# One static order of a fused attention and expert kernel replaced by another: the same events of its streams, merged differently

**Profile.** The page is one execution under the profiler, slowest core; times in us unless marked ns, Lnnn a source line. Parts: engine busy times, 40 slices in busy tenths (PEclk is TensorE's granted clock), DMA queues, the critical chain, the costliest instruction groups (busy, mean ns, idle before and its releaser), DMA issues.

```text
span 651.1 us, 12482 instructions
## 1 busy us (share of the span) xinstructions
PE 561.9 (86%) x4424; PEld 367.3 (56%) x4424; DVE 452.6 (70%) x1774; ACT 364.5 (56%) x579; POOL 155.2 (24%) x298
## 2 busy tenths in 40 slices
PE   3356477689997999999999899998999899999997
PEld 2232023445574547756568554865467455766987
DVE  3799857944998499666995689766896649821321
ACT  3222554487364854667538765487536773487443
POOL 4130231134120512223213222224211320133100
PEclk9986589688999899988999999999999899999999
DMA  6730600015003500044000530026000250000000
GB/s 223 195 82 13 186 23 2 5 50 163 2 2 109 140 1 3 6 141 104 1 2 8 178 66 1 6 72 173 1 3 6 90 138 2 6 20 2 1 17 17
DMA packets 29404, 36.76 MB, mean 56 GB/s; under 512 B 3482, under 2 KB 25166, under 8 KB 29006
## 3 DMA queue, kind: packets, MB, share of 16 engines
q1 hardware_dynamic: 29054, 35.43, 19.4%
q10 hardware_dynamic: 288, 0.52, 0.2%
HBM read 20.82 MB, written 15.38 MB: 56 GB/s over the span
## 4 chain that ended last, share of the span: by engine, by line
PE 48%; DVE 34%; ACT 11%; issue 5%; POOL 1%; DMA 1%; DVEq 0%; ACTq 0%; POOLq 0%
DVE junk L1033 18%; PE accum_y L883 11%; PE work L762 8%; ACT pT L603 6%; PE score L867 4%; PE work L707 4%; DVE rope_b L1011 3%; PE work L708 3%; PE work L709 3%; PE work L716 3%; PE work L699 3%; PE score L856 2%; PE work L752 2%; PE work L694 2%; DVE rope_a L1008 1%
## 5 line engine op out<-in xcount | busy, mean ns | idle before, releaser
L1033 DVE CUSTOM_DVE_ANT_0 junk<-score,mask_q 128x384 bf16<-128x384 f32 (+3 forms) x512 | 217.0, 486 | 25.2 <-PE score L856 24.2
L603 ACT ACTIVATE pT<-score 128x1024 f32<-128x1024 f32 x160 | 157.1, 1028 | 19.7 <-PE score L867 19.1
L514 POOL TENSOR_SCALAR_AFFINE_SELECT pT<-pT 128x256 f32<-128x256 f32 (+1 forms) x224 | 96.8, 448 | 243.3 <-ACT pT L603 240.9
L883 PE MATMUL accum_y<-w,hid 128*128 128x128 f32 x1024 | 142.1, 284 | 2.6 <-ACT hid L677 2.6
L883 PEld LDWEIGHTS accum_y<-w,hid 128*128 128x128 f32 x1024 | 131.9, 196 | 17.2 <-issue 7.2
L677 ACT ACTIVATE hid<-work,b 128x512 f32<-128x512 f32 x128 | 87.1, 690 | 73.3 <-PE work L709 72.8
L867 PE MATMUL score<-qs,ks 64*128 64x512 bf16 (+3 forms) x512 | 59.2, 316 | 23.6 <-ACT pT L603 17.9
L856 PE MATMUL score<-ks,qs 64*128 64x384 bf16 (+3 forms) x512 | 61.4, 321 | 20.9 <-DVE row_max L1033 15.7
L762 PE MATMUL work<-pT,v 128*32 128x512 f32 (+3 forms) x1024 | 77.1, 442 | 0.2 <-POOL pT L514 0.2
L707 PE MATMUL work<-xe,w 128*128 128x512 f32 x128 | 64.2, 502 | 5.6 <-DVE rope_b L1011 5.4
L867 PEld LDWEIGHTS score<-qs,ks 64*128 64x128 bf16 x512 | 18.1, 96 | 64.2 <-ACT pT L603 26.8
(11 more groups left out here) (154 smaller groups left out, 713.4 us busy)
## 6 DMA issues: line engine op xcount, KB each, us to landing
qs<-q_stack_d SPq DMA_DIRECT2D x32, 256.0 KB, 4.2
ks<-k_stack_d SPq DMA_DIRECT2D x32, 192.0 KB, 4.3
q_stack_d<-parts SPq DMA_DIRECT2D x8, 384.0 KB, 2.6
k_stack_d<-parts SPq DMA_DIRECT2D x8, 384.0 KB, 3.8
q_stack_d<-parts SPq DMA_DIRECT2D x8, 256.0 KB, 2.2
k_stack_d<-parts SPq DMA_DIRECT2D x8, 256.0 KB, 2.4
x_item<-in_x SPq DMA_DIRECT2D x4, 256.0 KB, 9.2
w<-in_W2T SPq DMA_DIRECT2D x1, 1024.0 KB
```

The source lines that it names most:

```text
L514: ins = pool.affine_select(out=tile, in_=tile, compare_op=ALU.is_ge, fill=0.0, base=0, pattern=[[0, tile.shape[1]], [1, P]], channel_multi ...
L603: nc.scalar.activation(dst, src, ACT.Exp, scale=SCALE).then_inc(sc_free[i].sem, 1)
L883: last = pe.matmul(accum_y[:, t * P:(t + 1) * P], hid[:, c % 4, t * P:(t + 1) * P], w2[:, c, :], start=False, stop=(c == NCH - 1 and t == ...
L1033: ins = V_.tensor_tensor_reduce(junk[:, i, spare:spare + cols], SC[i][:, j, to:to + cols], mask_q[:, T - cols:T], 1.0, -3e38, ALU.add, ALU ...
```

**Starting point.**

| what | before |
| --- | --- |
| median of 3 runs | 648.86 us (648.43 to 650.95) |
| the profiled execution, and its span | 652.89 us, 651.1 us |
| TensorE busy | 561.9 us, 86% |
| VectorE busy | 452.6 us, 70% |
| ScalarE busy | 364.5 us, 56% |
| GpSimd busy | 155.2 us, 24% |
| mean granted TensorE clock | 0.939 |
| the chain that ended last, by engine | PE 48%, DVE 34%, ACT 11%, issue 5% |
| its largest lines | DVE maxima L1033 18%, PE expert output L883 11%, PE weighted sum L762 8%, ACT exponential L603 6%, DVE rope L1011 3% |

**Computes.**

```python
def block(x):                       # _L0_ffn_ref
    x = x + mla_attention(rmsnorm(x, norm1_w), ...)   # 16 heads, causal, softmax, rope
    x = x + moe(rmsnorm(x, norm2_w), ...)             # top-1 of 4 experts, hidden 512
    return x

def middle(x):                      # _L0_attn_ref
    sim = einsum('bil,bjl->bij', x, x) / max(norm_i * norm_j, 1e-8)
    return einsum('bij,bjl->bil', softmax(sim), x) + x

x = x + 0.5 * block(layernorm(x))
x = x + middle(layernorm(x))
x = x + 0.5 * block(layernorm(x))

def apply_rope(x):                  # on q and on k
    ...
    return concatenate([x1 * cos - x2 * sin, x1 * sin + x2 * cos], axis=-1)
```

**Patch.** Only the string `MERGE` differs. It holds the same number of events of each stream; no instruction is added, removed or given another shape. The tally in the description of the change is the reckoning with which the string was made, and is no part of the kernel. The letters of the streams are told above; 0 and 1 are two setup events. Counted by position, with ten `f` to the front of each of items 0 to 3, 24 `m` of item 0 and 21 `s` of each item: before, rope of item 1's `K` comes after 16 `m` of item 0, and item 1's `m` begin after 10 `s` of item 0; after, rope of item 1's `K` comes after all 24 `m` of item 0, and item 1's first `m` comes after all 21 `s` of item 0.

```diff
--- before.py
+++ after.py
@@ -124,16 +124,16 @@
 STREAMS = "fmspoce"
 
 MERGE = """
-ff0fffffffffs1fmmfmmmmmmmmmfmmfmfmmfffssmmmfsmssmssfmssmmmmpsmsmspsspsmmspsspsmsmpmmpmmspmmcccmmmmcf
-mmmcmfccofoeffsseessfeessffcsspsecfsspeefeesspssepssemsemmpmmecsemsepmmpmmpeemmcecefmmeeecfmmsmcfemf
-meemmeecffemeccfoeeeeefffoesseseesccssesssffeeesmpsmffpmsfffssffffsmffmmpmmpffsmpsmfssesfpemmpmmpeec
-mmceeceefcmmsemmeecfemmfeefeeefffcceesseessceesoefffeoeesspssceepssceesmfeemmpmfsesmeffmmfpffsseemmp
-msfpsmceesmemsfffemmpmmpeemmffcfemcmcffefmeeceeefccesfessoefsscfeeefsoffeesspcffssfpeeeesseeefssceee
-fmmpmmffeesmemmfffsspfmfsfemmpmsffsmemsfpecmmpfmepmmcsccmmffmeeeecmeeeeffcceeofsscefcssfeeessfffeeps
-soefffepsseeecsseefsseeffemmeefmmefmsemmpfssffsscfffpmspmmpefmmffpmepmmcfcfcfemmeeeeefmmsmfmeecmfeef
-eeecssessocescscfffosspeessffeeepssecesspssepsmpmsemmespmmeemmeemscemmpmepmmcecmmceeesmmeemmcmeeemec
-eeceeeccosseeessoeesseesseesspsseepsspssceepsspsseeeppcepeeceeceeeeceeceeceeeocceeeeecoeeeeceeeeeeee
-eeeceeeeeeeeeeeeeeee
+ff0ffffffffsf1fmmmmmmmmmfmmfmmmmmmmsmssfmmmmfssmsfssffsspssfssfppsspssspsmpmmpmpmmccfmmsmmfcmmmmmmmm
+mmmcfmfcoccffssfoeefsseecssesecssfpssefeepsspssepemmpmsepssesemscemmpmmpsmmcecfmmeeememcfmemmefmfmee
+mcmeecmfeefcofeeecsseefssefeoesfseeesspsscpesfmemmeesmesscffemspsfmpemmpmmffeeemsfffsmfsfscpfefmmpmm
+eepfmmcecfcmmmsfeecemeeeffceeefccsseofsseffeesseeffssoefepsscpffeesseeeessffpssceeffesmfpsfsfffmsffm
+mpmmppmmpffeefcmmffmmeeceefmmesccemmeeemfmcemmmefeccmeeofeffeessfccsseefefssoeeesfecesspesspefessfpm
+meeefmmpeeffsmcfssffsffsmpsspffmmeffefmmeeemmpmmpfffceecfmmseeemfmmefcmefmcfmffeecceeeeosscfsseefoee
+ssceecssfeesspsfmemseffsmpesmemmfpsmemmffsfssfpmmpmecfsmpfesmffffmmpmmpeemmcemfcfmeceeecsffeceefosse
+ecfsseeffssfeefssfpsseesscsopfpsspecsseesspsmemmeemmepemmpmmeemmeecmmpeeemmeemmemsccmmmeeeeemceeeece
+ecsseccsseccssoeeesspssoeepsseeesspsseeepsspssceeeppeepecceeceeeceeeeceeceeeecceeeoeecoeeeeeceeeeeee
+ceeeeeeeeeeeeeeeeeee
 """
 
 
```

**After the run.** New time over old: 0.9858, so faster.

The new order takes 641.18 us (638.95 to 642.74) against 649.9 us (648.43 to 652.85) for the old one beside it: a ratio of 0.9858, 95% interval 0.9809 to 0.9906. The profiled execution took 642.74 us, its span is 641.0 us. TensorE is busy 559.2 us (561.9 before), VectorE 454.6 us, ScalarE 361.9 us.

A forecast was written before the change was run, and what follows sets the result against it. TensorE was taken to bound the kernel, busy 561.9 of 651 us, with VectorE setting the early pace. 648.9 us less 4 at the start and 1 in the steady part gave about 644 us, within 633 to 659.

The forecast's parts named there:

- Only idle time can move: Whole kernel: no instruction changes, so only idle time moves; TensorE idles 89 us of 651, 30 us between 40 and 120.
- The 4 us of gain at the start: Before item 0's experts: its maxima run ahead of item 1's rope, outputs up to 8.3 us earlier, net 4 us gained.
- 4 given back: At the start: item 1's maxima wait for item 0's scores, VectorE has little but rope during exponentials; loss 4 us.
- The 1 us of gain in the steady part: From 120 us on: rope placed where VectorE has room saves TensorE perhaps 1 us more of waiting.
- The other side: At the start: VectorE idles about 12 us, item 1's maxima and experts come later, about 659 us; slower had chance 0.32.

**Why the prediction was right on the time and wrong on the place.**

**The main cause.** The new order is faster because, behind item 0's first expert activation, it does not lose time to rope's VectorE instructions as the old order does. With three of the four that stand ahead of each cast cut to 16 of 512 columns, the old order falls to 0.9659 of the old kernel's time (0.9636 to 0.9682), while the new one goes only from 0.9858 to 0.9768, and its lead turns into a lag of 7.2 us (637.41 against 630.23). From the first expert activation to the end that cut saves the old order 18.2 us and the new one 2.2. No run took as much VectorE time off other work, so that it is rope, and not VectorE's time in general, rests on the waits: with the cut, TensorE in the old order waits 9.8 us less there for exponentials behind rope's casts and for PSUM banks that rope still reads, and its idle time falls by 9.4 us; the other 8.8 us are its busy time for the same matmuls, at a granted clock of 1.00 instead of 0.98.

In the old order the splits of K (ScalarE's casts, VectorE's subtractions) come straight behind their product from item 3 on, and in three of these items those of Q have only one event between, so ScalarE comes to the cast while VectorE is still at rope: it waits 45.3 us for rope and its subtractions, against 16.9 in the new order. What stands behind the cast in ScalarE's queue, exponentials and expert activations, comes late. Behind the first expert activation TensorE waited 12.0 us for exponentials and 5.4 us for such banks; in the new order it waits 1.9 and none, and 4.8 us more for maxima. In all its idle time there went from 35.1 to 27.9 us. At item 3's K the old order lost 3.12 us of TensorE in one piece this way, and the granted clock was 0.54 in the 6 us behind it.

The Trainium skill, page "TensorE: Matmul & The Clock Gate", section "Architectural detail: the array is 16× 32×32, not 1× 128×128", says that ScalarE and VectorE take their queues strictly in order; the trace agrees for ScalarE: at item 3's K the scores ended before 207.2 us, and their exponential started at 210.13, behind two casts.

**Direction, time and range.** 644 us within 633 to 659 were forecast, with 0.47 on faster by over 0.5%; 641.18 us were measured, a ratio of 0.9858 (0.9809 to 0.9906). That holds, but by luck in its parts: 4 us were forecast at the start, where none was gained, and 1 us behind it, where some 7 were.

**Only idle time can move.** The forecast began with this: no instruction changes, so the sum can move only through idle time. It did not hold quite: of the 10.1 us between the two profiled spans 7.4 are TensorE's idle time, and 2.7 its busy time for the same 4,424 matmuls. The granted clock was 0.74 against 0.79 ahead of the first expert activation and 0.99 against 0.98 behind it. Where it was 0.78 in both orders, with rope cut short, the 22 matmuls that the new order does earlier took 4.5 us; so of the 7.9 us by which TensorE is busier ahead of that point, some 3 are an estimate of what the lower clock cost, and behind it some 6 of the 10.6 us of busy time saved are an estimate of what the higher clock gave back.

**The 4 us of gain at the start.** This step failed, in its loss and not in its gain. The forecast had item 0's maxima, freed of item 1's rope, bring item 0's outputs forward by up to 8.3 us, less 4 given back because VectorE would have little to do. The outputs did come forward: item 0's output projection starts at 104.58 us instead of 113.08, 8.5 us earlier. But its router starts at 127.54 instead of 121.73, 5.8 us later, so 14.3 us were given back and not 4. VectorE's idle time was little of the reason, as item 1's maxima end only 2.1 us later (124.1 and 126.1 us). The main reason is TensorE's queue: between item 0's projection and the transposes ahead of its router stand 14 of item 1's 20 events of maxima (4 in the old order), and their matmuls wait for VectorE's reductions. So the first expert activation comes at 139.1 us, not earlier than the old order's 131.4, and TensorE idles 53.9 us until then, against 54.1. With the new order up to item 0's first expert event and the old one behind it, the kernel took 650.24 us against 650.38, ratio 0.9988 (0.9959 to 1.0017).

**The 1 us of gain in the steady part.** The mechanism, that rope stands where VectorE has room and TensorE waits less, was right; its size was not. With the old start and the new order behind it the kernel took 644.19 us, ratio 0.9889 (0.9832 to 0.9945), so about 1.1% of the 1.4% lie here, some 7 us in place of 1. The mistake was in reading the profile: TensorE looked nearly full behind 120 us, and so only small waits seemed left. They are small each, but they add up to 35.1 us of idle time behind the first expert activation (27.9 in the new order), four times the gain that was to be explained, and the waits around rope (45.3 us on ScalarE, and 13.1 on VectorE for the products that rope reads) stood in the list of waits.

**The other side.** It was to come by VectorE idling in item 0's exponentials, item 1's maxima and the experts some 12 us later, and 659 us (648.9 + 12 would be 661). Item 1's maxima ended 2.1 us later. The experts did come later, by 7.7 us, by the other way that is told above, but a later first expert activation alone did not show in the time: with the new start and the old order behind it, it came 5.1 us later, at 136.5 us, and the time was 650.24 us against 650.38.

**What the room does and does not explain.** Without it the new order loses: with the splits of items 3 to 7 moved back to straight behind the products, and the transposes of the normalised latent (zn) with them, the new order took 673.51 us, and ScalarE's wait for rope went from 16.9 to 33.5 us; what the transposes did in this was not told apart, but TensorE's wait for zn rose by 6.5 us. Room does not suffice: with room of at least four events put between product and split in the old order, ScalarE's wait fell from 45.3 to 28.9 us, and the time only to 648.05 us, ratio 0.997 (0.9932 to 1.0009). There TensorE's wait for exponentials behind the first expert activation fell from 12.0 only to 7.4 us, and its wait for banks that rope still reads, 5.4 us in the old kernel and gone from the new one, stayed at 6.0. Nor does ScalarE's wait for rope set the time by its length: with rope cut short in the old order it was 26.9 us, hardly less than the 28.9, and the time was 630.23 us. How the gain is shared among the casts, those banks and the granted clock is open; the banks alone were not tried.

**What to carry to other kernels.**

In a static order for engines that take their queues in order, an instruction is placed well when what it needs is ready as its turn comes; count every instruction of the producing engine, or the consumer stands at the head of its queue and holds up work that has nothing to do with it. Read the list of waits of the engines that do not bind, too: ScalarE was busy 56% of the span and waited 45 us for rope, with exponentials that TensorE needed behind it. But count at the engine that binds what such a wait costs: with ScalarE's wait cut to 28.9 us by room alone, the time hardly moved. Work that is moved up gains nothing where its next step then stands behind other work in some queue: here a projection 8.5 us earlier gave a router 5.8 us later. An engine that is 93% busy over 520 us still idles 35 us, so add up the idle time of a long stretch before calling it full.

**What the runs showed of the hardware.**

A stall cost TensorE more than its length. Behind the 3.12 us of idle time in the old kernel the granted clock of the next 5.9 us was 0.54, and eight matmuls that took 1.16 us before it took 2.08. Over the whole stretch behind item 0's first expert activation, the old order's matmuls kept TensorE busy 484.6 us at a granted clock of 0.98, and with rope cut short 475.8 us at 1.00. The Trainium skill, page "TensorE: Matmul & The Clock Gate", section "What's actually happening", says that the lower clock is TensorE's default state and that activity releases it; the trace agrees, with the 0.54 behind the stall here, 1.00 again between 217.1 and 225 us after TensorE had worked without a pause from 211.2 on, and 1.00 between 200 and 211.2 us of the new kernel, which has no such stall there.

A VectorE instruction on 16 columns was far from 32 times shorter than one on 512: rope's sum took 175 ns (median) instead of 691, so the cut saved 24.5 us of VectorE time (452.6 to 428.0 us) and not the 30 that were expected.
